# Four projection units made together, the last two strips taken block by block, and stores and low parts moved in the order of the work

### What does this kernel compute?

```python
q = _rmsnorm(x @ wq.T + bq, gq).reshape(B, L, H, D)
k = _rmsnorm(x @ wk.T + bk, gk).reshape(B, L, H, D)
v = (x @ wv.T + bv).reshape(B, L, H, D)
k_sh = k[:, idx]                      # 16 shifts of the sequence
v_sh = v[:, idx]
q_all = jnp.stack([q] + [jnp.roll(q, c, axis=-1) for c in CHANNEL_SHIFTS], axis=0)
scores = jnp.einsum('cblhd,bslhd->blhsc', q_all, k_sh) * scale
mixed = jnp.einsum('blhsc,c->blhs', scores, w_mix[0])
attn = jax.nn.softmax(mixed, axis=-1)
out = jnp.einsum('blhs,bslhd->blhd', attn, v_sh).reshape(B, L, H * D)
return out @ wo.T + bo
...
def _quantize(w):
    gamma = jnp.mean(jnp.abs(w))
    return jnp.clip(jnp.round(w / (gamma + EPS)), -1.0, 1.0)
x1 = _bitlinear(x, w1)                # x @ _quantize(w).T
x2 = _bitlinear(x, w2)
hidden = jax.nn.sigmoid(x1) * x2
return _bitlinear(hidden, w3)
...
x = _layernorm(x + attention(x))
x = _layernorm(x + ffn(x))
```

### What was edited?

Four things change in the order of the work; what is computed stays the same. (1) The first four units (strip 0, blocks 0 to 3) are made together: for each weight piece the matmuls of all four blocks are issued, and the x pieces of the four blocks are loaded with the first weights. The loads of the constants (biases and gains) go behind those pieces. (2) The last two strips are taken block by block: both strips for block 0, then for block 1, and so on; statistics, norms, transposes, row stores and sums follow each block. The sums of the last pair go to a place of their own, so that they don't wait for the row stores; the last bias goes to a tile of its own. (3) In the load queue the stores of attention results come behind the weight loads of the slot, and the loads of those results two slots later. (4) On VectorE, where at most two pieces fall due in a slot, their low parts come behind the first attention item. ScalarE takes the absolute sums of the weights ahead of its attention items.

```diff
 NQ0 = 160
 NL0 = NU - 32
 US_MM = 0.216
+NI = 4
+
+
+NM = NU - 16
+
+
+def strip_of(u):
+    return u // 8 if u < NM else NSTRIP - 2 + (u - NM) % 2
+
+
+def block_of(u):
+    return u % 8 if u < NM else (u - NM) // 2
 
 
 def unit(u):
-    return STRIPS[u // 8] + (u % 8,)
+    return STRIPS[strip_of(u)] + (block_of(u),)
+
+
+def last_slot(tb):
+
+    return NSLOT - 16 + 2 * tb + 1
 
 
 S_OF = {(s[0], s[1], s[3]): i for i, s in enumerate(STRIPS)}
...
 PU = {}
 _n = 0
 for _u in range(NU):
-    _S = _u // 8
-    if _u % 8 == 7 and LASTW[_S]:
+    _S = strip_of(_u)
+    if block_of(_u) == 7 and LASTW[_S]:
         PU[_u] = ("w", CB[_S] + len(STRIPS[_S][2]))
     else:
         _n += 1
...
 
     per = {}
     for q in range(4):
-        per.setdefault(-1, []).append(("X", 0, 0, q))
+        for tb in range(NI):
+            per.setdefault(-1, []).append(("X", 0, tb, q))
         for i in range(4):
             per[-1].append(("W", 0, 4 * q + i))
-    for tb in range(1, 8):
+    for tb in range(NI, 8):
         for q in range(4):
             per.setdefault(tb - 1, []).append(("X", 0, tb, q))
     for tb in range(8):
...
         for i in range(len(STRIPS[S][2])):
             if S <= 20:
                 at = fu - 7 + i if i < 6 else fu - 1
+            elif S < NSTRIP - 1:
+                at = fu - 8 + i
             else:
-                at = fu - 8 + i
+                at = fu - 16 + min(i + 1, 7)
             per.setdefault(at, []).append(("W", S, i))
     out = []
     for at in sorted(per):
...
     hst = [sb("hst%d" % i, 1024, BF16, at=o_stg + 4096 + 2048 * i) for i in range(NHS)]
     gam2 = sb("gam2", 1024 * NGB, at=o_acc + 49152)
     p1c = pad
+    xsum = {nm: sb("xsum" + nm, 1024, at=at) for nm, at in
+            (("S1", o_w), ("S3", o_w + 4096), ("S2", o_w + 8192), ("S4", o_stg + 4096))}
     u2 = sb("u2", 512, at=o_acc + 61440)
     u3 = sb("u3", 512, at=o_acc + 63488)
     hid = [sb("hid%d" % i, 1024, BF16, at=o_acc + 49152 + 2048 * i if i < HE else o_xs + 2048 * (i - HE))
...
              "S1": (1, 1024), "S3": (1, 0), "S2": (0, 0), "S4": (0, 1024)}
 
     def part_ap(nm, i, off, n):
+        if i == 3 and nm[0] == "S":
+            return ap(xsum[nm], off, [[1, n]])
         b, c0 = PLACE[nm]
         return ap(acc, acc_row(2 * i + b) + c0 + off, [[1, n]])
 
...
                     st_["tr"] = need
             n = len(js)
             for i, j in enumerate(js):
+                if u < NI:
+                    break
                 if tb == 0 and NEWW[S]:
                     need_piece(W_IDX[(S, i)])
                 if S in (0, SWAPS[0]) and j % 4 == 0:
...
                     m.then_inc(pe_w, 1)
                 elif i == n - 1:
                     m.then_inc(pe_u, 1)
+
+        def proj_first():
+
+            for j in range(16):
+                need_piece(W_IDX[(0, j)])
+                for tb in range(NI):
+                    need_piece(X_IDX[(0, tb, j // 4)])
+                    e.matmul(bank_of(tb), xs_ap(tb, 0, j), w_ap(j, 0), start=(j == 0), stop=False)
+                    e.matmul(bank_of(tb), xs_ap(tb, 0, j), w_ap(j, 1), start=False, stop=False)
+                    m = e.matmul(bank_of(tb), xs_ap(tb, 1, j), w_ap(j, 0), start=False, stop=(j == 15))
+                    if j == 15:
+                        m.then_inc(pe_u, 1)
 
         def tr_ao(st, tb):
             n = TR_N[(st, tb)]
...
                     m.then_inc(pe_g2, 1)
 
         e.wait_ge(c_ld, 48)
-        for v in range(NSLOT + 4):
+        for v in range(NSLOT + 3):
             u = PLAN[v]["u"] if v < NSLOT else None
-            if u is not None:
+            if u == 0:
+                proj_first()
+            elif u is not None:
                 proj(u)
             if v == S_GAM:
                 e.wait_ge(dv_g, 1)
...
             if v < NSLOT:
                 for st, tb in PLAN[v]["tr"]:
                     tr_ao(st, tb)
-            if v == NSLOT + 2:
-                first(0, 0)
-                first(0, 1)
-            i = v - (NSLOT - 8) - 5
-            if i in (0, 2, 4, 6):
-                tr_x2(i // 2, SUM)
-            i = v - (NSLOT - 8) - 3
-            if i in (0, 2, 4, 6):
-                tr_x2(i // 2, RAW)
+            for i in range(4):
+                if v == last_slot(2 * i + 1) + (4 if i < 3 else 3):
+                    tr_x2(i, SUM)
+            for i in range(4):
+                if v == last_slot(2 * i + 1) + 2:
+                    tr_x2(i, RAW)
         for p in range(NPR):
-            for q in range(2 if p == 0 else 0, 7):
+            for q in range(7):
                 first(p, q)
             if p in G2_RED:
                 w = G2_RED[p]
...
                 e.drain(fusable=True)
                 e.tensor_tensor(acc_ap(ds, tb), acc_ap(ds, tb), eb, ALU.add).then_inc(dv_xr, 1)
                 if tb == 0:
-                    e.wait_ge(bo_ld, 16 * (ds + 1))
+                    e.wait_ge(bo_ld, 16 * (ds + 1) if ds < 2 else 64)
                 e.drain(fusable=True)
-                e.tensor_tensor(acc_ap(ds, tb), acc_ap(ds, tb), pad[:, 0:512], ALU.add).then_inc(dv_bo, 1)
+                e.tensor_tensor(acc_ap(ds, tb), acc_ap(ds, tb), (pad[:, 0:512], x2t[:])[ds == 3], ALU.add).then_inc(dv_bo, 1)
 
         def low(k):
             e.wait_ge(ac_hi, k + 1)
...
         e.wait_ge(c_ld, 48)
         for k in FEEDS[-1]:
             low(k)
-        for v in range(NSLOT + 5):
+        for v in range(NSLOT + 4):
             pu = PLAN[v - 1]["u"] if 1 <= v <= NSLOT else None
             u = PLAN[v]["u"] if v < NSLOT else None
             if pu is not None:
                 evac(pu)
             if v == S_GAM + 1:
                 threshold(0)
-            tb = v - (NSLOT - 8) - 2
-            if 0 <= tb < 8:
-                norm(tb, ap(acc, acc_row(tb), [[1, 2048]]), lnmv, lnrs, ac_ln, dv_x2)
+            for tb in range(8):
+                if v == last_slot(tb) + 2:
+                    norm(tb, ap(acc, acc_row(tb), [[1, 2048]]), lnmv, lnrs, ac_ln, dv_x2)
             if 1 <= v <= NSLOT:
                 for st, tb in PLAN[v - 1]["tr"]:
                     tr_low(TR_N[(st, tb)], tb, 4 * st)
-            i = v - (NSLOT - 8) - 6
-            if i in (0, 2, 4, 6):
-                xc_low(i // 2, SUM)
-            i = v - (NSLOT - 8) - 4
-            if i in (0, 2, 4, 6):
-                xc_low(i // 2, RAW)
-            if u is not None:
-                for k in FEEDS[u]:
+            for i in range(4):
+                if v == last_slot(2 * i + 1) + (5 if i < 3 else 4):
+                    xc_low(i, SUM)
+            for i in range(4):
+                if v == last_slot(2 * i + 1) + 3:
+                    xc_low(i, RAW)
+            late = [] if u is None else FEEDS[u]
+            if len(late) > 2 or late and PLAN[v]["bg"][0] == PLAN[v]["bg"][1]:
+                for k in late:
                     low(k)
-            tb = v - (NSLOT - 8) - 1
-            if 0 <= tb < 8:
-                stats(tb)
+                late = []
+            for tb in range(8):
+                if v == last_slot(tb) + 1:
+                    stats(tb)
             if u is not None and NSLOT - 16 + 2 <= v < NSLOT - 16 + 6:
                 quant(v - (NSLOT - 16 + 2))
             if v == S_SSQ:
...
             if v < NSLOT:
                 for b in range(*PLAN[v]["bg"]):
                     kind, st, i, _ = BG[b]
+                    if b == PLAN[v]["bg"][0] + 1 or b + 1 == PLAN[v]["bg"][1]:
+                        for k in late:
+                            low(k)
+                        late = []
                     if kind == "sc":
                         score(st, i)
                     elif kind == "av":
...
 
         for k in FEEDS[-1]:
             high(k)
-        for v in range(NSLOT + 5):
+        for v in range(NSLOT + 4):
             pu = PLAN[v - 1]["u"] if 1 <= v <= NSLOT else None
             u = PLAN[v]["u"] if v < NSLOT else None
             if 1 <= v <= NSLOT:
                 for st, tb in PLAN[v - 1]["tr"]:
                     tr_high(TR_N[(st, tb)], tb, 4 * st)
-            i = v - (NSLOT - 8) - 6
-            if i in (0, 2, 4, 6):
-                xc_high(i // 2, SUM)
-            i = v - (NSLOT - 8) - 4
-            if i in (0, 2, 4, 6):
-                xc_high(i // 2, RAW)
+            for i in range(4):
+                if v == last_slot(2 * i + 1) + (5 if i < 3 else 4):
+                    xc_high(i, SUM)
+            for i in range(4):
+                if v == last_slot(2 * i + 1) + 3:
+                    xc_high(i, RAW)
             few = u is not None and len(FEEDS[u]) <= 4
             if few:
                 for k in FEEDS[u]:
...
                     e.wait_ge(dv_sm, st + 1)
                     e.activation(ap(sc, st * 512, [[1, 512]]), ap(sc, st * 512, [[1, 512]]),
                                  ACT.Exp).then_inc(ac_ex, 1)
+            for g in GAM.get(v, []):
+                e.wait_ge(gam_ld[g % GB], 16 * (g // GB + 1))
```

(76 more changed lines are left out.)

### Where does the old version spend its time?

The page is one execution under the profiler, slowest core; times in us unless marked ns, Lnnn a source line. Parts: engine busy times, 40 slices in busy tenths (PEclk is TensorE's granted clock), DMA queues, the critical chain, the costliest instruction groups (busy, mean ns, idle before and its releaser), DMA issues.

```text
span 3994.9 us, 56350 instructions; the slowest of 8 cores (3960.8 to 3994.9 us)
## 1 busy us (share of the span) xinstructions
PE 3773.3 (94%) x17318; PEld 1717.1 (43%) x17318; DVE 2807.9 (70%) x4482; ACT 1100.8 (28%) x3150; POOL 713.4 (18%) x612
## 2 busy tenths in 40 slices
PE   7999899989798999799998699999999999999998
PEld 2444344434343444344444444444444444444443
DVE  5527788868788897686857555555688887667765
ACT  3432433333323114344520233333333320000000
POOL 0002101121111211221100433333333331000000
PEclk9999899999899999899999699999999999999999
DMA  7859656787676867876762267777878886847743
GB/s 214 247 178 296 194 152 187 247 257 237 194 237 206 293 203 259 269 261 219 237 208 77 108 221 240 228 241 218 253 257 258 262 263 202 296 153 234 225 152 133
DMA packets 335177, 880.56 MB, mean 220 GB/s; under 512 B 38432, under 2 KB 38688, under 8 KB 322336
## 3 DMA queue, kind: packets, MB, share of 16 engines
q1 hardware_dynamic: 239952, 608.48, 48.9%
q0 software_dynamic: 54784, 197.16, 15.9%
q10 hardware_dynamic: 40144, 71.33, 4.8%
HBM read 744.70 MB, written 132.13 MB: 219 GB/s over the span
## 4 chain that ended last, share of the span: by engine, by line
PE 59%; DVE 17%; DMA 12%; DVEq 6%; issue 3%; ACT 3%; SPq 1%; ACTq 0%; POOL 0%; POOLq 0%
PE bank L802 8%; PE bank L803 8%; PE pair L802 6%; PE pair L803 6%; PE bank L741 5%; PE bank L742 5%; PE bank L743 5%; DVE ab L987 5%; DVE pair L956 4%; DVEq L949 4%; PE bank L822 4%; PE bank L823 4%; PE pair L822 4%; PE pair L823 4%; DMA kv<-v_h 3%
## 5 line engine op out<-in xcount | busy, mean ns | idle before, releaser
L741 PE MATMUL bank<-ws,xs 128*128 128x512 bf16 x2992 | 1146.2, 383 | 133.8 <-DVE ws L922 120.7
L742 PE MATMUL bank<-ws,xs 128*128 128x512 bf16 x2992 | 1146.0, 383 | 0.0
L743 PE MATMUL bank<-ws,xs 128*128 128x512 bf16 x2992 | 1145.1, 383 | 0.0
L741 PEld LDWEIGHTS bank<-ws,xs 128*128 128x128 bf16 x2992 | 294.8, 99 | 514.6 <-issue 175.6
L743 PEld LDWEIGHTS bank<-ws,xs 128*128 128x128 bf16 x2992 | 295.1, 99 | 361.1 <-issue 14.4
L742 PEld LDWEIGHTS bank<-ws,xs 128*128 128x128 bf16 x2992 | 294.6, 98 | 349.9 <-issue 10.3
L1077 DVE TENSOR_SCALAR qa<-fw,th 128x1024 bf16<-128x1024 f32 x352 | 265.1, 753 | 208.2 <-PE bank L823 79.4
L987 DVE SCALAR_TENSOR_TENSOR ab<-kv,sc,ab 128x128 f32<-128x128 f32 x1440 | 391.3, 346 | 21.4 <-DMA kv<-v_h 20.9
L1404 POOL DMA_DIRECT2D kv<-k_h x208 | 143.4, 690 | 1142.8 <-DVE sc L959 679.7
L956 DVE TENSOR_TENSOR pair<-ab,kv 128x1024 f32<-128x1024 f32 (+1 forms) x224 | 242.1, 1081 | 72.5 <-DMA kv<-k_h 52.3
L822 PE MATMUL pair<-q,hid 128*128 128x512 bf16 x704 | 266.8, 379 | 4.0 <-DMA hid<-hd_h 1.9
(11 more groups left out here) (131 smaller groups left out, 5191.2 us busy)
## 6 DMA issues: line engine op xcount, KB each, us to landing
fw<-w SPq DMA_DIRECT2D x352, 512.0 KB, 7.1
gam<-w SPq DMA_DIRECT2D x176, 512.0 KB, 7.0
kv<-k_h POOLq DMA_DIRECT2D x168, 512.0 KB, 7.6
kv<-v_h POOLq DMA_DIRECT2D x168, 512.0 KB, 7.0
xs<-xs_h SPq DMA_DIRECT2D x56, 1024.0 KB, 11.5
gam<-w SPq DMA_DIRECT2D x176, 256.0 KB, 5.3
sg_h<-sg ACTq DMA_DIRECT2D x88, 256.0 KB, 6.7
sg<-sg_h SPq DMA_DIRECT2D x88, 256.0 KB, 6.7
```

Source lines behind the costliest of these rows:

```text
L741: e.matmul(bk, xs_ap(tb, 0, j), w_ap(ci, 0), start=(i == 0), stop=False)
L742: e.matmul(bk, xs_ap(tb, 0, j), w_ap(ci, 1), start=False, stop=False)
L743: m = e.matmul(bk, xs_ap(tb, 1, j), w_ap(ci, 0), start=False, stop=(i == n - 1))
```

### What were the times without the change?

| what | value |
|---|---|
| time, median of 3 (lowest to highest) | 3989.49 us (3989.32 to 4334.9) |
| time of the profiled execution | 3996.51 us |
| its span, slowest core (3) | 3994.9 us |
| span of the other cores | 3960.8 to 3991.9 us |
| mean granted TensorE clock, core 3 | 0.970 |
| TensorE busy | 3773.3 us (94%) |
| VectorE busy | 2807.9 us (70%) |
| ScalarE busy, GpSimd busy | 1100.8 us (28%), 713.4 us (18%) |
| DMA | 880.56 MB, mean 220 GB/s |
| TensorE busy from 0 to 100 us | 71.0 us, idle 29.0 us |
| TensorE busy from 400 to 1800 us | 1291.7 us, granted clock 0.96 |
| TensorE busy from 2100 to 2200, from 2200 to 2300 us | 86.9 us at clock 0.94, 63.8 us at 0.62 |

### Did it help?

Change in run time: -0.57%.

The changed kernel took 3970.32 us in the median. The ratio of its runs to those of the kernel before is 0.9943, with a 95% interval of 0.9924 to 0.9963: about 23 us faster (0.57% of 3989.5), by a difference that is clear of the noise; 50 us were forecast. Some executions of both kernels (up to 4601 us before and 4405 us with the change) were disturbed on a whole die and stand in no ratio. The profiled execution took 3969.46 us, with a span of 3967.9 us on core 6 (before 3994.9 us on core 3).

A forecast was written before the change was run, and what follows sets the result against it. The prediction took TensorE, busy for 94% of the span, to bound the kernel, so only idle time could be won: 5 (start) + 25 (end of projections) + 20 (middle) = 50 us, from 3989.5 to 3940 us, range 3900 to 3978 us.

The forecast's parts named there:

- the start: First 100 us, where TensorE idles 29.0 us: making four units at once uses each weight piece four times; 5 us won.
- the end of the projections: Last two strips: three of four row pairs finish inside them, and GpSimd's wait for row stores leaves the path; 25 us won.
- Where TensorE waits: Whole kernel: TensorE is busy 94%, so only idle time can be won; its largest wait, weight low parts, is 120.7 us.
- the estimated 57 us: Start: 32 pieces must be staged before any unit ends, at the pace of the ring of four near 57 us.
- the estimated 78 us: Start: the fifth unit starts near 78 us, after VectorE evacuates three units, against just under 82.68 us before.
- 46 us behind the last unit: End of the projections: one row pair and the first seven products remain behind the last unit, some 46 us.
- The middle: After the start: an attention item fills VectorE's waits for ScalarE; 20 us back of roughly 98 us of weight waits.
- The forecast's second part: Middle: attention stores no longer hold up weight loads; counted within the 20 us, with no size of its own.
- The strongest way to the other side: Low parts come later at each strip's start and the interleaved last strips win nothing; the time would be 4005 us.

### Why the prediction had the direction and missed the size

The main cause of the gain is VectorE's new order in the middle: one attention item goes ahead of the low parts of the weights. With the old orders put back on VectorE and ScalarE, the ratio to the kernel before went from 0.9943 to 0.999, and the stretch between the evacuations of the 17th and the 208th unit from 1849.3 us back to 1878.0 us (1879.6 us in the kernel before); with only ScalarE's order put back that stretch stayed at 1854.7 us. Over all executions the old orders cost 17.0 us (median core, 3953.6 to 3970.6 us). The direction of the forecast and its range (3900 to 3978 us) held, but the size of 50 us did not: 23 us were measured. Two terms of the sum failed, the start (5 us won forecast, 6.5 us lost) and the end of the projections (25 us forecast, 10.3 us measured).

- **Where TensorE waits.** The forecast said that only idle time of TensorE could be won back, above all its 120.7 us for low parts of weights. That holds: those waits fell to 81.6 us.
- **The start: the step that failed in sign.** The forecast was 5 us won by four units made at once; 6.5 us were lost by the median of the cores. The pieces were staged at 53.5 us, near the estimated 57 us, and the fifth unit started at 82.8 us in place of the estimated 78 us. The sum left out that TensorE ends the first of the joint units only at 58.3 us and that the constants, put behind the pieces, let its evacuation start at 62.45 us, at most 4.1 us after that. More important, the count ended at the fifth unit. The first evacuation came at 63.3 us in place of 43.4 us (medians), and VectorE must do all eight evacuations of this strip and the low parts of the next strip's weights before TensorE can go on. With the first four units made one after the other again the 17th unit came at 217.9 us, against 221.5 us with four at once and 215.0 us before; the 2.9 us that stay go with the moved constants, by a path that is not shown. With the x pieces of the last four blocks made ready ahead of those evacuations and the stores of the first four x blocks issued one by one, TensorE did the fifth unit 19 us sooner, and the 17th came at 221.5 us all the same: TensorE's idle time there was slack behind VectorE's chain of evacuations and low parts (with 5.6 us of waiting for ScalarE in it), which is what sets the end of the start.
- **The end of the projections: a term of 25 us that measured 10.3 us, for another reason.** The forecast held that block order wins because three of four row pairs are finished inside the last two strips. With the strips one after the other again the stretch took 232.2 us, against 232.0 us in block order and 242.3 us before. So block order gave nothing: the work behind the last evacuation shrank from 108.8 to 92.5 us, and the last two strips grew from 123.4 to 140.4 us. The forecast said that they would stretch, and took the stretch as smaller than the saving. The 10 us came from the row stores being issued slot by slot, with which the 13.9 us that TensorE waited for GpSimd's sums were gone; this rests on the place of the gain, ahead of the last evacuation, as the stores alone were not put back. The forecast named that wait, but as a part of the gain and not as all of it. Its 46 us behind the last unit were too few: in the profile of the changed kernel the last matmul of the projections is at 2228.1 us and the sum behind the seventh product starts at 2293.8 us, 66 us. The eight transposed groups of the third pair's sums stand there too, which the estimate put inside the strips, and TensorE's granted clock was 0.56 of full speed between 2229 and 2268 us, near its lower level of 1.2 GHz, after stretches of waiting.
- **The middle: 20 us forecast, about 17 us measured.** The profiled pair of executions says 30.3 us, but it lies 13 us further apart as a whole (36.0 us by the median core) than the kernels do over all their executions (22.7 us). The mechanism was named rightly: an attention item fills VectorE's waits for ScalarE, which fell from 111.5 us before to 73.0 us (from 100 to 2070 us; medians of the cores 108.4 and 70.9 us), and TensorE's waits for weights there fell from 97.9 to 65.1 us. The forecast's second part, that the attention stores no longer hold up weight loads, shows no gain: 1.6 us are left for it by difference, inside the scatter of 7.4 us of that stretch, and it wasn't tried alone. With the stores and loads moved and the old orders, TensorE waited 13.3 us less for weights than before and 11.0 us more at the transposes of the attention results (medians).
- **The strongest way to the other side** was 4005 us, with late low parts and last strips that win nothing; its 15 us above the kernel before were not added up from rows. The interleaved strips did win nothing, but the waits of TensorE for low parts of weights fell in the middle.
- **From one execution to the metric.** The forecast, and the table of stages, read one execution of each kernel. Within one execution the cores lie up to 38 us apart at the end of the middle (2070.6 to 2108.8 us before), and the median core of the profiled execution before was 9.3 us above the mean of 16 executions. With 6.5 us lost at the start, about 17 us won in the middle, 10.3 us at the end of the projections and 2.0 us behind, the sum is the 23 us measured. The 17 us of the middle are what the measured whole leaves beside the other terms; that the old orders cost 17.0 us over all executions bears them out.

### What carries over to other kernels?

Before filling an idle matmul engine at the start, add up what the engine that evacuates must do until the next strip can run; if that is the longer sum, starting the evacuations later loses time however well the matmuls are fed. Before crediting a stage with tens of microseconds, compare the profiled executions with the mean of all executions of each kernel. In a queue that also carries loads, count the bytes of the stores ahead of each small load, and issue a store where its data is ready, not behind a loop. Where an in-order engine waits for another for a microsecond at a time, putting one ready item ahead of the waiting one can pay: here it gave about 17 us, and the two reorderings of the matmuls gave nothing (the last strips) or lost 3.6 us (the start).

### What did the runs show of the hardware?

While GpSimd adds, a VectorE addition with both inputs in SBUF can take far longer (up to 2.57 us in place of 0.69 us). In the changed kernel from 2178 to 2192 us:

```profile
2180.33 4.83 POOL L1467 TENSOR_TENSOR acc<-acc 128x1024 f32<-128x1024 f32 x2 [0.20 <-POOL acc L1467]
...
2182.41 0.69 DVE L948 TENSOR_TENSOR acc<-bank,acc 128x512 f32<-128x512 f32 x1 [1.99 <-PE bank L769]
2183.19 2.52 DVE L951 TENSOR_TENSOR acc<-acc,ev 128x512 f32<-128x512 f32 x1
2185.80 0.69 DVE L955 TENSOR_TENSOR acc<-acc,pad 128x512 f32<-128x512 f32 x1
```

L948 reads a PSUM bank and an SBUF row and keeps its 0.69 us; L951 reads two SBUF tiles and ends only after GpSimd's second sum (2185.16 us), having taken 2.52 us. In block order GpSimd's sums fall among the evacuations, and the mean of L951 is 1076 ns over 16; with the strips one after the other it is 692 ns over 18. With L955 (909 ns over 8) that is 16 x 0.384 + 8 x 0.217 = 7.9 us of VectorE, a price of block order (the normalizations, L1082, went the other way, from 1563 to 1346 ns over 8, 1.7 us). The Trainium skill, "SBUF — State Buffer", section "Who interferes with whom", states that a VectorE instruction with two SBUF inputs contends with a GpSimd instruction that reads SBUF, as its second input comes through the read interface that the two share, and that one with at most one SBUF input (outside of certain fast modes) does not contend. The 2.52 us of L951 and the 0.69 us of L948 agree.
